# Zero matmuls around the score weights, an earlier xt load and new instruction orders in a graph network kernel

## The edit

Three matmuls on zeros are put ahead of the wait for the short vectors, and two between the matmuls of the score constant and those of the score weights. ScalarE issues the load of the first graph's xt ahead of the activation that loads the table. The lists of TensorE, ScalarE, VectorE and GpSimd get new orders; what each call computes stays. The diff below leaves out the reordering of ScalarE and VectorE in the hidden layer and of one `shift` of VectorE in the last norm.

```diff
--- before.py
+++ after.py
@@ -290,6 +290,7 @@
                     nc.tensor.matmul(bank[0][1], zeros[:, 0:P], zeros[:, :], start=True, stop=True)
 
             def vector_columns():
+                fill(3)
                 pe.wait_ge(vec_loaded, 3 * DMA)
                 nc.tensor.transpose(bank_vec, vec[:, :], ident[0:3 * DB, 0:3 * DB]).then_inc(score_ps, 1)
 
@@ -334,6 +335,7 @@
                 last.then_inc(score_ps, 1)
 
             def score_weights():
+                fill(2)
                 pe.wait_ge(vcols_done, 1)
                 pe.wait_ge(wvt_loaded, DMA)
                 halves = vcols[:, 0:2 * DB].rearrange("p (s a) -> p a s", a=DB)
@@ -505,26 +507,26 @@
             pe.wait_ge(ident_done, 2)
             zero_banks()
             keep_warm(8)
-            project_first(0, 1, 0)
-            project_first(1, 1, 2, 3)
+            project_first(0, 0)
+            project_first(1, 0)
+            project_first(0, 1)
+            project_first(1, 2, 1, 3)
             vector_columns()
-            project_first(1, 0)
+            project_first(0, 2)
             score_constant()
             score_weights()
-            project_first(0, 2)
             add_hop_biases()
-            project_first(2, 0)
+            project_first(0, 3)
             project_y2(0, 0, 1, 2, 3)
-            project_first(2, 1, 2)
+            project_first(2, 0, 1)
             transpose_si(0)
-            project_first(0, 3)
-            project_first(2, 3)
             project_y2(1, 0, 1, 2, 3)
-            project_xw(0, 1)
+            project_xw(0)
+            project_first(2, 2, 3)
             transpose_si(1)
-            project_xw(2)
+            project_xw(1)
             hop_one(0)
-            project_xw(3)
+            project_xw(2, 3)
             hop_one(1)
             hop_two(0, 0, 1, 2, 3)
             hop_two(1, 0, 1, 2, 3)
@@ -537,22 +539,22 @@
             hidden(0, 2, 3)
             hidden(1, 0, 1, 2)
             transpose_h(0, 0)
-            hidden(1, 3)
             transpose_h(0, 1)
             transpose_h(1, 0)
+            hidden(1, 3)
+            hidden_out(0, 0)
             transpose_h(1, 1)
             transpose_h(0, 2)
-            hidden_out(0, 0)
+            transpose_h(0, 3)
+            transpose_h(1, 2)
+            transpose_bw()
+            transpose_h(1, 3)
+            hidden_out(0, 1)
             hidden_out(1, 0)
-            hidden_out(0, 1)
-            transpose_h(1, 2)
-            transpose_h(1, 3)
-            transpose_h(0, 3)
-            transpose_bw()
+            hidden_out(0, 2)
             hidden_out(1, 1)
-            hidden_out(0, 2)
+            hidden_out(1, 2)
             hidden_out(0, 3)
-            hidden_out(1, 2)
             hidden_out(1, 3)
             edges_of_hw(0)
             edges_of_hw(1)
@@ -697,86 +699,86 @@
                     act.wait_ge(ln_shift_done[g], c // 2 + 1)
                     nc.scalar.activation(y[g][:, c, :], y[g][:, c, :], ACT.Identity, bias=ln_shift[g][:, c:c + 1],
                                          scale=rstd[2][g][:, c:c + 1]).then_inc(out_done[g], 1)
+            load_first_xt()
             load_table()
-            load_first_xt()
+            x_hi(0)
             wb_part_hi(0)
-            x_hi(0)
             wb_part_hi(1)
             x_hi(1)
+            bk_hi()
             x_hi(2)
             wb_part_hi(2)
-            bk_hi()
             wa_part_hi()
             score_w_hi()
+            next_x_hi(0)
             y2_part_hi(0, 0)
-            next_x_hi(0)
+            next_x_hi(1)
             y2_part_hi(0, 1)
-            next_x_hi(1)
             y2_part_hi(0, 2)
             y2_part_hi(0, 3)
             score_row(0)
             scores(0, 0)
+            y2_part_hi(1, 0)
+            exps(0, 0)
+            y2_part_hi(1, 1)
             scores(0, 1)
-            exps(0, 0)
-            y2_part_hi(1, 0)
-            y2_part_hi(1, 1)
             scores(0, 2)
-            exps(0, 1)
             y2_part_hi(1, 2)
             y2_part_hi(1, 3)
             alpha_hi(0, 0)
+            exps(0, 1)
+            exps(0, 2)
             scores(0, 3)
-            exps(0, 2)
-            exps(0, 3)
             alpha_hi(0, 1)
             score_row(1)
+            exps(0, 3)
+            scores(1, 0)
+            scores(1, 1)
             alpha_hi(0, 2)
-            scores(1, 0)
+            scores(1, 2)
             alpha_hi(0, 3)
-            scores(1, 1)
             exps(1, 0)
             exps(1, 1)
-            scores(1, 2)
-            alpha_hi(1, 0)
-            alpha_hi(1, 1)
             exps(1, 2)
             scores(1, 3)
+            alpha_hi(1, 0)
+            exps(1, 3)
+            alpha_hi(1, 1)
             xw_out(0)
             xw_out(1)
             xw_out(2)
-            exps(1, 3)
+            alpha_hi(1, 2)
             xw_out(3)
-            alpha_hi(1, 2)
             v_part_hi(0)
             alpha_hi(1, 3)
             v_part_hi(1)
-            x1_part_hi(0, 0, 1)
+            x1_part_hi(0, 0)
             w1_part_hi()
-            x1_part_hi(0, 2, 3)
+            x1_part_hi(0, 1, 2, 3)
             x1_part_hi(1, 0, 1, 2, 3)
...
@@ -1045,158 +1047,159 @@
             vector_columns()
             x_lo(2)
             bk_lo()
-            wb_part_lo(2)
             wa_part_lo()
             score_w_lo()
+            wb_part_lo(2)
             y2_part_lo(0, 0)
-            xw_out(0)
+            next_x_lo(1)
             y2_part_lo(0, 1, 2)
             score_parts(0)
             y2_part_lo(0, 3)
-            next_x_lo(1)
             next_x_lo(0)
+            xw_out(0)
             xw_out(1)
-            incidence_t(0, 0)
             incidence_t(1, 0)
+            incidence_t(0, 0, 1)
+            y2_part_lo(1, 0)
+            incidence_t(0, 2)
+            alphas(0, 0)
+            y2_part_lo(1, 1, 2, 3)
+            score_parts(1)
+            alpha_lo(0, 0)
+            alphas(0, 1)
+            alphas(0, 2)
+            incidence_t(0, 3)
+            incidence_t(1, 1)
+            alpha_lo(0, 1)
+            incidence_t(1, 2)
+            alphas(0, 3)
             xw_out(3)
-            incidence_t(1, 1)
-            alphas(0, 0)
-            y2_part_lo(1, 0)
-            incidence_t(0, 1)
+            incidence_t(1, 3)
+            alpha_lo(0, 2)
             xw_out(2)
-            y2_part_lo(1, 1)
-            alphas(0, 1)
-            y2_part_lo(1, 2, 3)
-            score_parts(1)
-            incidence_t(1, 2)
-            alphas(0, 2)
-            alpha_lo(0, 0)
-            incidence_t(0, 2)
-            alphas(0, 3)
-            alpha_lo(0, 1, 2)
-            incidence_t(0, 3)
             alpha_lo(0, 3)
             alphas(1, 0)
             alphas(1, 1)
-            incidence_t(1, 3)
-            alpha_lo(1, 0, 1)
             alphas(1, 2)
+            alpha_lo(1, 0)
+            alphas(1, 3)
+            alpha_lo(1, 1)
             first_hop(0)
-            alphas(1, 3)
             incidence(0, 0)
             alpha_lo(1, 2)
+            incidence(0, 1)
             v_part_lo(0, 0)
-            incidence(0, 1)
             alpha_lo(1, 3)
-            incidence(0, 2, 3)
-            v_part_lo(0, 1, 2, 3)
+            v_part_lo(0, 1)
+            incidence(0, 2)
+            v_part_lo(0, 2, 3)
+            incidence(0, 3)
+            incidence(1, 0, 1, 2)
             first_hop(1)
             second_hop(0, 0)
-            v_part_lo(1, 0, 1)
+            v_part_lo(1, 0)
+            residual(0, 0)
+            v_part_lo(1, 1)
             second_hop(0, 1)
-            v_part_lo(1, 2)
-            residual(0, 0)
-            v_part_lo(1, 3)
+            statistics(0, 0, 0)
             residual(0, 1)
-            statistics(0, 0, 0)
+            second_hop(0, 2)
             statistics(0, 0, 1)
-            second_hop(0, 2)
+            v_part_lo(1, 2, 3)
             mean(0, 0, 0)
-            second_hop(0, 3)
             mean(0, 0, 1)
             residual(0, 2)
+            second_hop(0, 3)
+            statistics(0, 0, 2)
             residual(0, 3)
-            second_hop(1, 0)
             x1_out(0, 0)
-            residual(1, 0)
-            statistics(0, 0, 2)
-            second_hop(1, 1)
             mean(0, 0, 2)
             statistics(0, 0, 3)
+            x1_out(0, 1)
+            second_hop(1, 0)
+            second_hop(1, 1)
+            x1_part_lo(0, 0)
+            residual(1, 0)
             residual(1, 1)
+            mean(0, 0, 3)
+            second_hop(1, 2)
+            x1_part_lo(0, 1)
             statistics(0, 1, 0)
-            x1_out(0, 1)
-            x1_part_lo(0, 0)
+            x1_out(0, 2)
             statistics(0, 1, 1)
-            mean(0, 0, 3)
             mean(0, 1, 0)
-            second_hop(1, 2)
+            x1_out(0, 3)
+            mean(0, 1, 1)
+            residual(1, 2)
             second_hop(1, 3)
-            residual(1, 2)
-            incidence(1, 0)
-            x1_out(0, 2)
-            x1_part_lo(0, 1)
```

(100 more changed lines are left out.)

## The program it belongs to

```python
# x: (16, 512, 256); adj: (16, 512, 512), about 1.6% of the entries nonzero
def L0(X, A, Wv, bv, aw, ab, Wk, bk):
    Xw = X @ Wv + bv
    sj, si = Xw @ aw[:d, 0], Xw @ aw[d:, 0]
    e = leaky_relu(sj[:, None, :] + si[:, :, None] + ab[0], negative_slope=0.2)
    alpha = A * exp(e)
    transition = alpha / (sum(alpha, axis=-1, keepdims=True) + 1e-12)
    H, Xk = 0, X
    for k in range(3):
        H = H + Xk @ Wk[k] + bk[k]
        Xk = einsum('bij,bjd->bid', transition, Xk)
    return relu(H)

def hypergraph_conv(x, adj, W, b):
    H = (adj != 0)
    w = adj[:, 0, :]
    xw = einsum('ncd,hd->nch', x, W)
    Dn = inverse(einsum('nce,ne->nc', H, w))
    Be = inverse(H.sum(axis=1))
    m = Be[:, :, None] * einsum('nce,nch->neh', H, xw)
    return Dn[:, :, None] * einsum('nce,neh->nch', H, m) + b

def L1(x, adj, W1, b1, gamma, beta, W2, b2):
    h = layer_norm(relu(hypergraph_conv(x, adj, W1, b1)), gamma, beta)
    return hypergraph_conv(h, adj, W2, b2) + x

x = layernorm(x + L0(x, adj, ...))
x = layernorm(x + L1(x, adj, ...))
```

## Where the time went without the edit

| What | Value |
|---|---|
| Time, median of 2 runs | 120.84 us |
| Profiled execution, its own time | 121.06 us |
| Its span, slowest core (6) | 119.5 us |
| Spans of cores 0 to 7 | 117.3, 118.6, 119.5, 119.5, 118.9, 118.8, 119.5, 119.1 us |
| Mean granted clock of cores 0 to 7 | 0.996, 0.980, 0.976, 0.975, 0.976, 0.989, 0.976, 0.989 |
| TensorE (PE) busy | 108.9 us, 91% |
| VectorE (DVE) busy | 96.7 us, 81% |
| ScalarE (ACT) busy | 59.4 us, 50% |
| GpSimd (POOL) busy | 23.8 us, 20% |
| Chain that ended last | PE 80%, issue 6%, DVE 6%, POOL 3% |

### Its profile

How to read it: one execution, slowest core, us unless ns; L and a number is a source line. 1 busy time by engine, 2 the same in 40 slices (tenths; PEclk the granted TensorE clock), 3 DMA queues, 4 the chain that set the end, 5 groups by cost and what they waited for, 6 DMA issues and landing times.

```text
span 119.5 us, 2730 instructions; the slowest of 8 cores (117.3 to 119.5 us)
## 1 busy us (share of the span) xinstructions
PE 108.9 (91%) x753; PEld 100.9 (84%) x753; DVE 96.7 (81%) x266; ACT 59.4 (50%) x123; POOL 23.8 (20%) x43
## 2 busy tenths in 40 slices
PE   1999999999999999995999999999999999999900
PEld 1899996989998999994988888788999999999900
DVE  1146259999987979999999999979999993769960
ACT  4263073999999040133465435208956246530640
POOL 4000000000000000356200000000006979822640
PEclk9999599999999999999999999999999999999996
DMA  1899999860297789400000000000000000000055
GB/s 53 183 284 294 297 324 293 119 191 38 39 244 249 218 291 116 86 0 0 0 0 5 0 3 0 0 0 0 8 0 0 0 8 3 0 0 5 0 176 176
DMA packets 7570, 11.06 MB, mean 93 GB/s; under 512 B 507, under 2 KB 3972, under 8 KB 7556
## 3 DMA queue, kind: packets, MB, share of 16 engines
q1 hardware_dynamic: 7124, 10.36, 32.7%
q10 hardware_dynamic: 432, 0.52, 1.9%
HBM read 9.84 MB, written 1.05 MB: 91 GB/s over the span
## 4 chain that ended last, share of the span: by engine, by line
PE 80%; issue 6%; DVE 6%; POOL 3%; ACT 1%; DVEq 1%; POOLq 1%; ACTq 0%
PE banks L269 70%; PE banks L281 4%; PE banks L302 2%; PE banks L286 1%; POOL rstd L1251 1%; PE banks L297 1%; ACT one_hi L565 1%; DVE mean_var L949 1%; PE banks L375 1%; DVE xw L927 1%; POOLq L30 1%; DVE xw L944 1%; DVE big_lo L796 1%; DVE xw L937 1%; DVE ln_count L954 1%
## 5 line engine op out<-in xcount | busy, mean ns | idle before, releaser
L1251 POOL TENSOR_TENSOR rstd<-mean_var,minus_half 128x2 f32<-128x2 f32 x12 | 8.5, 712 | 87.3 <-DVE mean_var L949 87.2
L565 ACT ACTIVATE one_hi<-xw 128x256 fp32r<-128x256 f32 x16 | 6.2, 416 | 9.9 <-DVE xw L1008 5.2
L269 PE MATMUL banks<-two_hi,big_hi 128*128 128x258 f32 x32 | 9.1, 284 | 0.4 <-DVE big_lo L796 0.4
L269 PE MATMUL banks<-two_hi,inc 128*128 128x258 f32 x32 | 8.0, 291 | 1.4 <-DVE two_lo L796 1.4
L565 ACT ACTIVATE two_hi<-x 128x256 fp32r<-128x256 f32 x8 | 3.3, 418 | 12.0 <-DVE x L959 12.0
L269 PE MATMUL banks<-w_hi,big_hi 128*128 128x256 f32 x32 | 9.2, 286 | 0.0
L269 PE MATMUL banks<-one_hi,big_lo 128*128 128x256 f32 x32 | 9.1, 283 | 0.0
L269 PE MATMUL banks<-one_lo,big_hi 128*128 128x256 f32 x32 | 9.1, 283 | 0.0
L269 PE MATMUL banks<-one_hi,big_hi 128*128 128x256 f32 x32 | 9.0, 283 | 0.0
L269 PE MATMUL banks<-two_hi,big_lo 128*128 128x258 f32 x32 | 9.0, 281 | 0.0
L269 PE MATMUL banks<-w_hi,big_lo 128*128 128x256 f32 x32 | 9.0, 281 | 0.0
(11 more groups left out here) (146 smaller groups left out, 380.7 us busy)
## 6 DMA issues: line engine op xcount, KB each, us to landing
adj_in<-adjt SPq DMA_DIRECT2D x4, 512.0 KB, 10.2
adj_in<-adj SPq DMA_DIRECT2D x2, 1024.0 KB, 7.1
x_in<-x SPq DMA_DIRECT2D x2, 512.0 KB, 14.1
out<-xw SPq DMA_DIRECT2D x4, 256.0 KB, 2.3
xw<-L_gnn_Wk SPq DMA_DIRECT2D x4, 128.0 KB, 4.8
attn<-xt SPq DMA_DIRECT2D x2, 256.0 KB, 6.0
w_row<-adj SPq DMA_DIRECT2D x2, 256.0 KB, 10.2
attn<-L_gnn_W SPq DMA_DIRECT2D x1, 512.0 KB, 9.7
```

Of the source, the lines that this page charges most:

```text
L269: last = nc.tensor.matmul(to, left, right, start=(start and t == 0), stop=(stop and t == len(terms) - 1))
L565: nc.scalar.activation(dst, src, ACT.Copy, scale=scale).then_inc(signal, 1)
L1251: nc.gpsimd.tensor_tensor(rstd[n][g][:, b], mean_var[n][g][:, b, 1], minus_half[:, b], ALU.pow).then_inc(rstd_done[n][g], 1)
```

## Timing with the edit

Run time stayed within half a per cent, up by 0.41%.

The changed kernel is slightly slower: 121.82 us median of 43 runs against 121.27 us of 42 runs of the kernel before on the same chip, a ratio of 1.0041 with a 95% interval of 1.0022 to 1.0060. The forecast was 119.3 us. Medians are of all executions, while ratios and their intervals compare only executions in the faster of the chip's two states, so a ratio is not the quotient of two medians.

A forecast was written before the change was run, and what follows sets the result against it. TensorE was taken to set the pace. From 120.8 us: minus 0.7 (clock), plus 0.6 (fills), minus 0.2 (early xt load), minus 1.2 (stalls) gives 119.3 us, range 117.7 to 121.0 us.

The forecast's parts named there:

- TensorE sets the pace, so its stalls and its clock are all that counts: Whole kernel: TensorE is busy almost throughout, so what counts is its rate and its few stalls.
- 1.2 of 1.8 us of stalls come back: TensorE's waits for the low parts of x1 (1.4 us) and alpha (0.4 us): reordering regains 1.2 us.
- The fills cost 0.6 us net of idle time, the kept clock gives 0.7 us: Around the small score matmuls: five fills add 1.2 us, 0.6 us paid; keeping the clock up gains 0.7 us.
- The early xt load gives 0.2 us: At the start: TensorE's first real matmul waits for ScalarE's rounding of xt; issuing the load first gains 0.2 us.
- The later orders, transposes and tail, give nothing: Transposes, hidden layer and tail: the new orders act where TensorE doesn't stall and should give nothing.
- The way to the other side: Clock falls anyway, fills cost their full 1.2 us, alphas come late for hop_one: about 121.8 us; no chance of its own.

The follow-up runs named there:

- The first half with fills and early load: Kernel before plus fills, early xt load and new TensorE, ScalarE and VectorE lists up to hop_one and first_hop(1); 122.34 us, ratio 1.0078.

## Review

### Why the prediction was wrong

The main cause of the measured 0.41%: the new orders of the first 40 us. Made alone, they made the kernel slower by 1.45% (ratio 1.0100 to 1.0189), and the mean core by 1.5 us. The changed kernel without the zero matmuls and with the second graph's incidence calls at their old place, so with the early load and the other orders alone, was slower by 0.52% (1.0011 to 1.0093). The first half with fills and early load was slower by 0.78%, the whole change by 0.41%; their intervals overlap. The new orders behind hop_one can't stand alone: without the first half they made the kernel slower by 2.43%.

Two steps of the sum failed above all. It took 1.2 us from TensorE's stalls, where the traces show 0.5 us won behind edges_of_x and 0.5 us lost ahead of it. And it put the new orders up to hop_one at nothing, where they cost 0.35 us of idle TensorE time on every undisturbed core and 0.5% to 1.45% of the whole. Of the distance from 119.3 to 121.82 us, 0.43 us is the kernel before itself, which took 121.27 us beside the changed one and 120.84 us in the two runs that the forecast started from. The forecast change was -1.5 us, the measured one about +0.5.

- **TensorE sets the pace, so its stalls and its clock are all that counts: failed.** The prediction looked for gains in TensorE's two waits and passed over the orders up to hop_one, naming them only as a risk. From the transposes of the first graph's si to hop_two an undisturbed core takes 23.3 us instead of 22.6, 0.35 us of it moved work and 0.35 us loss. TensorE now stands idle on all eight cores for 0.4 us ahead of the second graph's y2 product. Putting 1.4 us of projection back ahead of that product didn't help: the stretch grew to 23.9 us and the ratio was 1.0108, with new waits for VectorE and ScalarE. So the way from y2 to the alphas is as tight there as TensorE's. The rest of the 1.45% is not traced to single calls. In that kernel edges_of_x to the hidden layer took 17.65 us (17.4 before on seven of eight cores) and from there to edges_of_hw 27.35 us (27.1). These 0.2 us each are not in the changed kernel (16.90 and 27.11 us), so they belong to the mixture of new and old lists and not to the measured 0.41%. The clock also fell on six of eight cores, against four before, which one execution each can't settle.
- **1.2 of 1.8 us of stalls come back: mis-sized, and one step missed.** The wait for the low part of x1 fell by 0.2 to 0.5 us on seven of eight cores, from 1.4 or 1.5 us to 1.0 to 1.2. The 0.4 us wait for alpha stood on one of eight cores before and so gave nothing on the others. What was missed: the incidence calls that left the crowded stretch went ahead of first_hop(1), where they need the second graph's adj. VectorE waited for it 0.7 to 1.4 us on four of eight cores, among them the two slowest, and the metric takes the slowest. From edges_of_x to the hidden layer the change saves 0.5 us, and from hop_two to edges_of_x it loses 0.48 us on the mean: together nothing. Putting the calls back brought no gain (1.0061, 1.0021 to 1.0100).
- **The fills cost 0.6 us net of idle time, the kept clock gives 0.7 us: the balance held, and the price nearly.** The five fills took 1.33 us of TensorE's time, 0.79 for three and 0.54 for two, from their start to that of the matmul behind them on core 5. But on cores whose clock didn't fall, the stretch from the first projection matmul to the transposes of the first si was only 0.6 us shorter on the mean without them (0.5 to 1.1 us in the other pairs of kernels with and without them). A fall of the clock costs 1.4 us on the core that has it: 12.5 to 12.7 us for that stretch against 11.1 to 11.3 on the other cores, in the changed kernel without the fills and with the incidence calls at their old place. Over all profiled cores the granted clock fell on 27 of 48 without fills and on 5 of 40 with them. In the kernel before the fills alone changed nothing that can be measured (1.0019, 0.9978 to 1.0059), and the changed kernel without them ran at 1.0042, where with them it ran at 1.0041. That the gain on the slowest core was put at 0.7 us, half of what a fall costs, was a guess from one core that happened to fit. The clock fell to the 1.2 GHz level behind the score matmuls of one and two columns: on core 6 of the kernel before 14 of them ran from 9.70 to 11.25 us, and the granted clock was 0.52 in 12 to 15 us. On four of the eight cores the same matmuls brought no fall there. The Trainium skill, page "TensorE: Matmul & The Clock Gate", section on the HAM clock gate, says that the gate's ratio follows how busy the array has recently been. The trace agrees on the cores where it fell.
- **The early xt load gives 0.2 us: failed.** ScalarE did get xt sooner: its rounding started at 3.93 us instead of 5.60 us on core 2. But the first projection matmul started at 6.00 us on the mean, against 6.08, since TensorE is in its eight warming transposes until about 6.0 us either way. With the first half's new orders and the load as before it started at 6.23 us on the mean, so the new order of ScalarE needs the early load to lose nothing here.
- **The later orders, transposes and tail, give nothing: held.** From the hidden layer to edges_of_hw it took 27.11 us against 27.13, and from there to the end 21.4 us on the mean against 21.7, where the cores of every kernel here spread over 21.2 to 22.2.
- The way to the other side was priced at 121.8 us, and the median is 121.82 us. That is luck: it was 1.0 us above its base and the measured loss is 0.5, and the road was another. The fills cost half of their time or a little more, and the clock still fell on two cores. The alphas were not late for hop_one: TensorE had no wait there in the changed kernel.

### What to carry to other kernels

When an order is changed on several engines, write down for each moved call what it waits for, loads included, and compare the load's issue with the new place: here three incidence blocks moved ahead of the arrival of a 1 MB load that lands 5 to 8 us after its issue. Time the halves of such a change both alone and together: 0.8% and 2.4% of loss apart made 0.4% together. Look at the mean core too: here it lost about 1 us where the slowest lost 0.6. Work that only keeps a clock up is paid on every core. Here the falls went from 27 of 48 cores to 5 of 40, the mean core paid about 0.5 us for it, and the slowest core gained nothing that can be measured.

### What the hardware showed beyond expectation

The start of the 2.4 GHz level isn't in the granted clock. It reads 1.00 in 6-9 us on core 1 of the changed kernel with neither the zero matmuls nor the early incidence calls, while the pitch of its 256-column matmuls, from start to start, is 0.21 us until 8.2 us and 0.12 us from 8.38 us on:

```profile
6.00:9.00 3.00, 3.00 (x18) 2.96 (x17) 0.76 (x2) 0.98 (x4) 0.00 (x0) 1.00 0.93 252
```

```profile
7.78 0.41 PE L269 MATMUL banks<-wb_lo,one_hi 128*128 128x256 f32 x1
7.99 0.41 PE L269 MATMUL banks<-wb_hi,one_lo 128*128 128x256 f32 x1
8.20 0.34 PE L269 MATMUL banks<-wb_hi,one_hi 128*128 128x256 f32 x1
8.38 0.28 PE L269 MATMUL banks<-wb_lo,one_hi 128*128 128x256 f32 x1
8.50 0.28 PE L269 MATMUL banks<-wb_hi,one_lo 128*128 128x256 f32 x1
```

The pitch halves while the record stays at 1.00. In the changed kernel the short pitch began at 6.35 us on core 5 and at about 8.6 us on core 0, and core 0 took 1.0 us longer from the first projection matmul to the transposes of the first si (12.44 against 11.42 us). The Trainium skill, page "TensorE: Matmul & The Clock Gate", section on the HAM clock gate, says that how many matmuls run at the lower rate at the start varies from run to run of one kernel; the spread between these two cores is of that kind. It is worth up to 1 us of TensorE's time, more than most terms of the prediction, so differences of half a microsecond ahead of the scores can't be read from single cores.
